# Second block of x consumed by quarters, one more half block of weights loaded ahead, half of the early gathers later

## The diff under test

Three edits. First, for the first two of the second block's four groups of 128 rows, keys and values are accumulated quarter by quarter; the two other groups follow when the whole block is there, as before. Second, 4,096 bf16 columns of the scratch tile `ms` become a place `M` of the weight stream. It is third in the order of filling and is filled once, when the first norm's sums are done. The second half of the rows to be scattered, which stood there, goes to `C0`. Third, only four of the eight early gathers stay early; the other four are issued behind the first four gathers of the higher slots, with a counter of their own.

```diff
-        "D": hv(rD), "E": hv(rE), "S": hv(rS),
+        "D": hv(rD), "E": hv(rE), "S": hv(rS), "M": hv(ms)[:, 4096:8192],
-    c_gl = cnt("c_gl")
+    c_gl = [cnt(f"c_gl{i}") for i in range(2)]
...
+    pair = [[None, None], [None, None]]
+    for q in range(4):
+        for s4 in range(2):
+            for k, wsl in enumerate((wkc, wvc)):
+                bi = 2 * (s4 + 1) + k
+                pe.after(xb[3][q], bfree[bi])
+                for jc in range(4 * q, 4 * q + 4):
+                    f = mm(bank[bi][:], xs(3, jc, s4), wsl(jc), jc == 0, jc == 15)
+                    if jc == 15:
+                        pair[s4][k] = pe.step(f)
+                    else:
+                        pe.do(f)
     for n, b in enumerate((3, 0, 1)):
...
-            toks = []
-            for wsl, bi in ((wkc, kb), (wvc, kb + 1)):
+            toks = pair[s4] if s < 6 else []
+            for wsl, bi in ((wkc, kb), (wvc, kb + 1)) if s >= 6 else ():
...
-    grow = lambda ti: hv(ms)[:, ti * 1024:(ti + 1) * 1024]
+    def grow(ti):
+        if ti < 4:
+            return hv(ms)[:, ti * 1024:(ti + 1) * 1024]
+        return slot["C0"][:, ti * 1024:(ti + 1) * 1024]
...
     def used(key, tok):
         hs = have[key][2]
+        if hs[0] == "M":
+            return
...
     stream_into(("C1", 1), wo_done[1][3])
+    stream_into(("M", 0), *ys2[1])
     stream_into(("B1", 0), t_d0)
...
-    def gather_low(src):
-        for ti in range(8):
-            po.do(gather(c_gl, glo(ti), src, ti))
+    def gather_low(src, th):
+        for ti in range(4 * th, 4 * th + 4):
+            po.do(gather(c_gl[th], glo(ti), src, ti))
...
-    gather_low(yd.ap()[0:BASE[ORDER[-1]], :])
+    gather_low(yd.ap()[0:BASE[ORDER[-1]], :], 0)
...
             if over and th == 0:
-                gather_low(src)
+                gather_low(src, 0)
             gather_high(src, th)
+            if th == 0:
+                gather_low(src, 1)
```

More of the change, by code:

```diff
@@ L1374, in build_nc @@
     accb_free = [t_land[i] for i in range(4)]
-    c_gl.v = 8 * 16
     def combine(ti):
@@ L1379, in combine @@
         a = ac.step(act(glo(ti), glo(ti), AF.Copy, scale=gat[:, ti:ti + 1]),
-                    (c_gl, c_gl.v))
+                    (c_gl[ti // 4], 4 * 16))
         t_acc[ti] = dv.step(stt(accb[b], ghi(ti), gat[:, 8 + ti:9 + ti], glo(ti),
```

## What the kernel has to compute

```python
# linear attention, 16 heads of 128, 4 key/value heads
q, k, v = x @ Wq.T + bq, x @ Wk.T + bk, x @ Wv.T + bv
sq, sk = elu(q) + 1, elu(k) + 1
kv, k_sum = einsum('bhsd,bhse->bhde', sk, v), sk.sum(axis=2)
attn = einsum('bhsd,bhde->bhse', sq, kv) / (einsum('bhsd,bhd->bhs', sq, k_sum)[..., None] + 1e-6)
x = layernorm(x + attn @ Wo.T)
# experts on a narrower h (2048 -> 1024), 8 experts of width 1024..4096, top 2
h = x @ down_w + down_b
gate, topi = top_2(softmax(x @ router_w + router_b - 1e-7 * cost))
out = sum over the two chosen: gate * (gelu(gelu(h) @ w1 + b1) @ w2 + b2)   # 0 rows where not chosen
out += 0.1 * (gelu(gelu(h) @ shared_w1 + shared_b1) @ shared_w2 + shared_b2)
out = out @ up_w + up_b + (gelu(x) @ core_w + core_b)
x = layernorm(x + out)
```

## Where the time went without the edit

| | before |
|---|---|
| median of 3 runs | 1225.2 us (1223.38 to 1325.75) |
| profiled execution | 1222.89 us, span 1221.3 us |
| TensorE busy | 1054.5 us (86%) |
| VectorE, ScalarE, GpSimd busy | 434.4, 281.5, 214.7 us |
| software DMA queue | 146.82 MB |
| chain that ended last | PE 51%, DMA 35%, DVE 5% |

### Its profile

One profiled execution on the slowest core, in us unless ns is written; L12 is line 12 of the kernel. 1 busy time (PEld: TensorE's weight loads), 2 busy tenths in 40 slices (PEclk: granted clock), 3 DMA queues, 4 the chain that ended last, 5 costly groups with the idle time before them and its releaser, 6 DMA issues.

```text
span 1221.3 us, 18253 instructions; the slowest of 8 cores (1208.3 to 1221.3 us)
## 1 busy us (share of the span) xinstructions
PE 1054.5 (86%) x7106; PEld 592.1 (48%) x7106; DVE 434.4 (36%) x731; ACT 281.5 (23%) x487; POOL 214.7 (18%) x292
## 2 busy tenths in 40 slices
PE   5599999998999899988898698976977877876897
PEld 2244443433444335455787564433565766653443
DVE  0323343545669783026311112210211111111476
ACT  0100133342223254345221010111111111111234
POOL 7000100000001000622122122111222121232100
PEclk9899999999999999989999899988999898998999
DMA  9999593406249816899999999999999999999934
GB/s 144 165 179 166 87 188 103 59 11 115 77 94 183 155 18 94 189 184 165 184 161 165 193 163 197 188 188 195 168 182 169 162 178 170 161 164 276 187 108 168
DMA packets 94096, 186.32 MB, mean 153 GB/s; under 512 B 7025, under 2 KB 11889, under 8 KB 94002
## 3 DMA queue, kind: packets, MB, share of 16 engines
q0 software_dynamic: 73216, 146.82, 75.5%
q1 hardware_dynamic: 20786, 38.25, 9.9%
HBM read 291.73 MB, written 27.53 MB: 261 GB/s over the span
## 4 chain that ended last, share of the span: by engine, by line
PE 51%; DMA 35%; DVE 5%; issue 4%; POOL 3%; ACT 1%; DVEq 0%; POOLq 0%; ACTq 0%; SPq 0%
PE bk L245 50%; DMA rC<-wts 11%; DMA rD<-wts 10%; DMA rS<-wts 7%; DMA rA<-x 4%; DVE ms L260 3%; PE bk L249 2%; DMA ms<-yd,slt 1%; DVE rA L260 1%; POOL xg L984 1%; DMA ms<-xg 1%; DMA xg<-ms,slt 1%; DMA yd<-ms 1%; DVE rA L274 0%; POOL rA L90 0%
## 5 line engine op out<-in xcount | busy, mean ns | idle before, releaser
L245 PE MATMUL bk<-rC 128*128 128x512 bf16 (+5 forms) x832 | 148.9, 336 | 34.4 <-DMA rC<-wts 31.0
L257 ACT ACTIVATE rC<-bk,sml 128x192 bf16<-128x192 f32 (+3 forms) x160 | 76.8, 481 | 434.8 <-PE bk L245 430.9
L245 PE MATMUL bk<-rD,rB 128*128 128x128 bf16 x2048 | 127.6, 227 | 35.8 <-DMA rD<-wts 35.0
L245 PEld LDWEIGHTS bk<-rD,rB 128*128 128x128 bf16 x2048 | 124.2, 102 | 42.0 <-issue 41.0
L245 PEld LDWEIGHTS bk<-rC 128*128 128x128 bf16 (+1 forms) x832 | 81.1, 102 | 96.8 <-issue 54.8
L260 DVE TENSOR_TENSOR rA<-rA,bk 128x512 f32<-128x512 f32 x64 | 43.3, 686 | 198.4 <-PE bk L245 198.4
L245 PE MATMUL bk<-rE,rC 128*128 128x512 bf16 (+1 forms) x408 | 92.2, 379 | 6.3 <-DMA rE<-wts 6.3
L90 POOL DMA_DIRECT2D rC<-wts x72 | 52.0, 755 | 247.8 <-PE bk L245 228.4
L245 PE MATMUL bk<-rC,rE 128*128 128x192 bf16 (+4 forms) x640 | 86.6, 294 | 2.0 <-DMA rE<-wts 2.0
L245 PE MATMUL bk<-rD,rA 128*128 128x512 bf16 x256 | 64.6, 411 | 27.3 <-DMA rA<-x 27.3
L90 POOL DMA_DIRECT2D rE<-wts x76 | 55.1, 736 | 148.8 <-PE bk L245 138.1
(11 more groups left out here) (121 smaller groups left out, 1211.8 us busy)
## 6 DMA issues: line engine op xcount, KB each, us to landing
rE<-wts POOLq DMA_DIRECT2D x76, 512.0 KB, 27.4
rC<-wts POOLq DMA_DIRECT2D x72, 512.0 KB, 27.8
rS<-wts POOLq DMA_DIRECT2D x40, 512.0 KB, 28.5
rD<-wts POOLq DMA_DIRECT2D x32, 512.0 KB, 22.8
rA<-x POOLq DMA_DIRECT2D x16, 512.0 KB, 48.4
yd<-ms SPq DMA_DIRECT2D x16, 512.0 KB, 9.7
out<-rA SPq DMA_DIRECT2D x32, 256.0 KB, 2.5
rB<-wts POOLq DMA_DIRECT2D x12, 512.0 KB, 12.4
```

The source lines that it names most:

```text
L245: return lambda e: e.matmul(o, lt, r, start=a, stop=z, skip_group_check=skip)
L257: return lambda e: e.activation(o, i, f, **kw)
```

## Forecast, written ahead of the run

The tensor engine was taken to wait for x at the front, weights in the experts, gathered rows and last weights at the end: 1225.2 - 11 - 5 - 2 = 1207 us, range 1198 to 1217 us.

## Timing with the edit

The edit saved 1.3% of the run time.

The changed kernel took 1208.35 us (median of 4 runs, 1208.14 to 1210.45), the kernel before beside it 1225.47 us; the ratio is 0.987, with a 95% interval of 0.985 to 0.9889. The prediction was 1207 us.

What follows compares the result with a forecast made beforehand.

Steps and rivals of the forecast that it cites:

- Front: Start of the kernel: tensor engine's 9.87 us idle and slow restart both go, 12 us at most; 11 us counted.
- Experts: Expert stage: bytes set the pace; one half block moved to idle DMA is 5.6 to 6.0 us, 5 us counted.
- End: End of the kernel: four gathers fewer ahead shorten the 7.46 us wait for the first combined rows; 2 us counted.
- that return: End of the kernel: the same gather bytes then come before the last up weights; 2 us still counted as gain.

## Review

### Why the prediction was right: the front and one half block, and nothing from the gathers

The kernel went from 1225.47 to 1208.35 us, 17.1 us less (ratio 0.987, 0.985 to 0.9889); 1207 us had been predicted, as 11 us from the front, 5 us from the extra half block and 2 us from the end. The main cause is the front: with the quarters alone the kernel took 1211.14 us where the kernel before took 1221.66 us beside it, and the cores' median spans were 12.2 us shorter on average. The extra half block alone made these spans 4.9 us shorter. The late gathers made no difference that can be seen in the changed kernel (spans 18.5 us shorter with them, 18.4 us without).

- **Front: idle time and slow restart both go, and the gain arrives.** Right. TensorE had waited 9.87 us for the rest of the second block of x and then needed 6.40 us for 16 matmuls that otherwise take 3.62 us, together 12.65 us. After, it goes on at 49.57 us without a gap, and the granted clock from 59.5 to 66 us is 1.00 where it was 0.56. With the quarters alone the keys were done 11.4 us and the first scatter was issued 11.3 us earlier. The step that carried this was that no wait for memory stood between the front and the experts; the traces show none between 70 and 470 us. The term was 11 us, the cores measured 12.2.
- **Experts: bytes set the pace, so a half block moved out of the stretch is worth its transfer.** Right, and supported by a counter-test. The DMA share was 1.05 to 1.06 before and 1.05 to 1.07 after, at the same 174 and 187 GB/s. With this part alone, loaded at 418 us ahead of an idle stretch of the DMA engines, the half block brought 4.9 us; loaded into the same place at 525 us, among the other weights, it brought nothing (0.3 us more than before, from two or three spans of each core). So neither one more place to load into nor the new place of the scattered rows is what pays, but bytes moved while nothing else moves. The term was 5 us: 5.6 to 6.0 us for a half block, less something because the place is not refilled. The 4.9 us agree, but they are known to a microsecond or two, and no run shows what a missing refill costs.
- **End: 2 us from fewer gathers in front.** Wrong step. The first wait did vanish (7.46 us before, none over 0.5 us after). But the same sixteen gathers and four half blocks of up weights still had to pass the same DMA engines, and the wait came back as 5.35 us for the second half's rows and 3.82 us for the up weights: all of TensorE's waits behind the experts were 12.7 us before and 12.5 us after on the slowest cores. The prediction named that return and still booked a rest of 2 us. What it left out: the gathers of the higher slots are issued only when the last expert's store has landed, and with four early gathers in place of eight the DMA engines had less to do until then (share 0.82 and 0.57 in two stretches of 4 us, 1.02 and 0.93 on the same core with all eight early). From TensorE's first instruction behind the experts to the end took 117.5, 118.9 and 119.4 us in the three profiles with late gathers, and 114.7, 116.7 and 117.0 us in three with all eight early (medians of the eight cores). Alone on the kernel before, the late gathers cost 2.7 us by the cores; in the changed kernel a cost did not show. Whether they cost up to 3 us or nothing stays open; a gain was not seen.
- **The sum came out so close by luck,** because its errors cancel: about 1 us too little at the front, 2 us too much at the end. Both are no larger than what the runs can tell apart.

### What to carry to other kernels

When a stage runs at a full DMA share, price a transfer taken out of it at its bytes over the GB/s of that stage (here 5.6 to 6.0 us, of which 4.9 us arrived), and check that it lands where the DMA share is low: the same buffer filled within the busy stage brought nothing. When an engine waits at the front for a whole block, count the slow restart with the idle time, and then look for the next wait for memory on the way to the end; here there was none before the experts, and about the whole of it arrived (12.2 of 12.65 us). Reordering transfers where the same bytes must pass in any case moves the wait (7.46 us became 5.35 us elsewhere), and can open a hole that the early ones had filled.

### What the runs showed of the hardware beside this

ScalarE stood still on single cores while the rows were scattered. The timeline of ScalarE on the slowest core of the kernel after:

```profile
490.83 0.69 ACT L257 ACTIVATE rD<-bk,sml 128x512 bf16<-128x512 f32 x1 [2.74 <-remote]
493.81 0.69 ACT L257 ACTIVATE rD<-bk,sml 128x512 bf16<-128x512 f32 x1 [2.29 <-remote]
499.67 1.84 ACT L257 ACTIVATE rD<-bk,sml 128x512 bf16<-128x512 f32 x3 [5.17 <-remote]
```

The profile names no releaser in the program for these 10.2 us, and TensorE waited 3.11 and 3.46 us for the activations. The kernel after shows such stalls on its cores 0 (4.09 and 2.21 us) and 1 (9.39 us) too; the kernel before on its cores 5 (6.04 us) and 7 (6.21 and 5.61 us), but not on its slowest core. Between the two profiles the slowest core's span fell by 14.6 us, the median of the cores' spans by 19.8 us (1219.25 to 1199.5 us). Whether the stalls are part of that difference is not shown: after, core 2 took 1204.9 us without one and core 0 took 1197.8 us with two. What ScalarE waits for was not tried.

The same kernel before took 1225.47, 1221.66 and 1232.67 us (medians) on three chips, a spread of 0.9%, about two thirds of the effect studied here.
